# An AdaLN layer on one core: the first score tile of each batch in native fp32, 128 keys wide

**Trace summary.** The page is one execution under the profiler, slowest core; times in us unless marked ns, Lnnn a source line. Parts: engine busy times, 40 slices in busy tenths (PEclk is TensorE's granted clock), DMA queues, the critical chain, the costliest instruction groups (busy, mean ns, idle before and its releaser), DMA issues. The chain is left out here.

```text
span 198.0 us, 3776 instructions
## 1 busy us (share of the span) xinstructions
PE 189.0 (95%) x1237; PEld 162.2 (82%) x1237; DVE 148.9 (75%) x401; ACT 125.7 (63%) x241; POOL 111.0 (56%) x148
## 2 busy tenths in 40 slices
PE   8899999998999999999999999999999999996992
PEld 7798987997598869986998789887989698874681
DVE  1528556974888698797898689768976498997974
ACT  2083465158695869486956875696669648839640
POOL 7425505956576777468837784767666403865000
PEclk9979999999999999999999999999999999999998
DMA  6883190033500003200200011001100110003015
GB/s 192 296 249 120 34 370 28 0 113 120 201 4 0 3 32 96 85 0 3 80 26 2 5 53 53 3 0 53 56 0 2 53 56 1 2 0 106 3 43 171
DMA packets 12359, 13.43 MB, mean 68 GB/s; under 512 B 1930, under 2 KB 11562, under 8 KB 12210
## 3 DMA queue, kind: packets, MB, share of 16 engines
q1 hardware_dynamic: 11076, 11.87, 18.0%
q10 hardware_dynamic: 1264, 1.32, 2.0%
HBM read 8.96 MB, written 4.23 MB: 67 GB/s over the span
## 5 line engine op out<-in xcount | busy, mean ns | idle before, releaser
L494 ACT ACTIVATE relu<-D,relu_bias,w1c 128x512 f32<-128x512 f32 x48 | 33.9, 785 | 6.7 <-PE D L748 6.7
L324 POOL TENSOR_SCALAR xn<-xs,negmean,rstd 128x256 f32<-128x256 f32 x58 | 32.2, 570 | 2.5 <-issue 2.2
L349 POOL TENSOR_TENSOR xs<-xs,y 128x512 f32<-128x512 f32 x15 | 19.3, 1288 | 23.5 <-DVE y L974 23.5
L339 POOL TENSOR_TENSOR h_lo<-h_full,h_hi 128x512 fp32r<-128x512 f32 x16 | 20.5, 1284 | 20.8 <-ACT h_hi L456 20.5
L316 POOL TENSOR_TENSOR rstd<-veps,minus_half 128x4 f32<-128x4 f32 x15 | 15.4, 1026 | 17.0 <-DVE veps L924 16.8
L912 DVE BATCH_NORM_STATS2 stat<-xs 128x6 f32<-128x256 f32 x60 | 21.7, 414 | 3.7 <-DMA xs<-L_attn_x 2.6
L463 ACT ACTIVATE probs<-B,negmax 128x128 f32<-128x128 f32 (+3 forms) x31 | 16.2, 526 | 12.5 <-DVE negmax L948 12.5
L612 PE MATMUL C<-v_hi,pt_lo 128*128 128x256 f32 x80 | 23.3, 291 | 0.0
L614 PE MATMUL C<-v_hi,pt_hi 128*128 128x256 f32 x80 | 22.6, 282 | 0.0
L613 PE MATMUL C<-v_lo,pt_hi 128*128 128x256 f32 x80 | 22.5, 281 | 0.0
L990 DVE SCALAR_TENSOR_TENSOR D<-relu,w2c,D 128x512 f32<-128x512 f32 x30 | 22.3, 745 | 0.1
(11 more groups left out here) (174 smaller groups left out, 532.1 us busy)
## 6 DMA issues: line engine op xcount, KB each, us to landing
xs<-L_attn_x SPq DMA_DIRECT2D x7, 512.0 KB, 3.6
out<-xs SPq DMA_DIRECT2D x14, 256.0 KB, 2.1
gates<-gate_scratch SPq DMA_DIRECT2D x1, 1792.0 KB, 8.3
wmod_sb<-L_wmod SPq DMA_DIRECT2D x2, 256.0 KB, 4.8
wmod_sb<-L_wmod ACTq DMA_DIRECT2D x2, 256.0 KB, 4.7
wmod_sb<-L_wmod SPq DMA_DIRECT2D x1, 512.0 KB, 8.3
xs<-L_attn_x SPq DMA_DIRECT2D x1, 256.0 KB, 2.8
xs<-L_attn_x ACTq DMA_DIRECT2D x1, 256.0 KB, 3.8
```

The source lines that it names most:

```text
L324: pool.tensor_scalar(xn[n][:, i, :], xs[:, b, i, :], negmean[n][:, i:i + 1], rstd[n][:, i:i + 1], ALU.add, ALU.mult).then_inc(xn_p[n], 1)
L339: pool.tensor_tensor(h_lo[:, k, :], h_full[0][:, k, :], f(h_hi[:, k, :]), ALU.subtract).then_inc(h_lo_made, 1)
L349: pool.tensor_tensor(xs[:, b, q, :], xs[:, b, q, :], y[:, q, :], ALU.add).then_inc(x2_p, 1)
L494: act.activation(relu[j][:, :], expand_bank(b, 0)[:, :], ACT.Relu, bias=relu_bias[:, j:j + 1], scale=w1c[:, j:j + 1]).then_inc(relu_a, 1)
```

**Timings so far.**

| what | value |
|---|---|
| median of 3 runs | 199.92 us (199.91 to 201.7) |
| the profiled execution: its time, its span | 200.3 us, 198.0 us |
| PE (TensorE matmul) | 189.0 us busy, 95% of the span |
| PEld (weight load) | 162.2 us, 82% |
| DVE (VectorE) | 148.9 us, 75% |
| ACT (ScalarE) | 125.7 us, 63% |
| POOL (GpSimd) | 111.0 us, 56% |
| granted TensorE clock, mean | 0.988 |

**Computes.**

```python
h = _layernorm(x, axis=-1) * (1 + ca) + sa
q, k, v = h @ WQ, h @ WK, h @ WV
scores = jnp.einsum('bsd,btd->bst', q, k) / sqrt(dk)
scores = jnp.where(causal[None, :, :], scores, -jnp.inf)
x = x + ga * jnp.einsum('bst,btd->bsd', softmax(scores), v)
h = _layernorm(x, axis=-1) * (1 + cb) + sb
s = jnp.einsum('btd,dm->btm', h, Win) + bin_
g = jnp.einsum('btmh,mh->btm', relu(s[..., None] * W1 + b1), W2) + b2
x = x + gb * (jnp.einsum('btm,md->btd', g, Wout) + bout)
```

**Change tried.** The first tile (i = 0) of every batch is computed as native fp32 matmuls, one for each of the two halves of the contraction, 128 keys wide, from an unsplit copy of the first 128 columns of t and from the unsplit h. The other three tiles are as before. ScalarE makes the copy, two activations of 128x128 in each batch, one right behind each t_hi. VectorE's t_lo, which is what lets v overwrite t's bank, waits for that copy as well, and ScalarE's next h_full waits until the first tile of the batch before has been computed.

```diff
+        t_first = sb("t_first", [P, KD, P])
...
             def modulate(n, b, k):
+                if n == 0 and b > 0:
+                    act.wait_ge(sc_pe, NT * (b - 1) + 1)
                 act.wait_ge(xT_pe[n], KD * b + k + 1)
...
                 act.activation(t_hi[:, m, :], A[m][:, :], ACT.Copy).then_inc(t_hi_a, 1)
+                if b > 0:
+                    act.wait_ge(sc_pe, NT * (b - 1) + 1)
+                act.activation(t_first[:, m, :], A[m][:, 0:P], ACT.Copy).then_inc(t_first_a, 1)
...
-                width = max((i + 1) * P, MIN_N)
                 dst = score_bank(b, i)
-                three(dst[:, 0:width],
-                      [lambda k, w=w: w[:, k, i * P:(i + 1) * P] for w in (t_hi, t_lo)],
-                      [lambda k, w=w: w[:, k, 0:width] for w in (h_hi, h_lo)], range(KD), more=True)
+                width = (i + 1) * P
+                if i == 0:
+                    pe.wait_ge(t_first_a, KD * (b + 1))
+                    for k in range(KD):
+                        pe.matmul(dst[:, 0:P], t_first[:, k, :], h_full[0][:, k, 0:P], start=(k == 0), stop=False)
+                else:
+                    three(dst[:, 0:width],
+                          [lambda k, w=w: w[:, k, i * P:(i + 1) * P] for w in (t_hi, t_lo)],
+                          [lambda k, w=w: w[:, k, 0:width] for w in (h_hi, h_lo)], range(KD), more=True)
                 pe.matmul(dst[:, i * P:(i + 1) * P], ident_bf[:, :], mask_bf[:, :], start=False,
                           stop=True).then_inc(sc_pe, 1)
...
             def low_t(b, m):
                 dve.wait_ge(t_hi_a, KD * b + m + 1)
+                dve.wait_ge(t_first_a, KD * b + m + 1)
                 dve.tensor_tensor(t_lo[:, m, :], A[m][:, :], f(t_hi[:, m, :]), ALU.subtract).then_inc(t_lo_d, 1)
```

More of the change, by code:

```diff
@@ L173, in adaln_layer @@
         h_hi_a, h_lo_made = sem("h_hi_a"), sem("h_lo_made")
-        t_pe, t_hi_a, t_lo_d = sem("t_pe"), sem("t_hi_a"), sem("t_lo_d")
+        t_pe, t_hi_a, t_lo_d, t_first_a = sem("t_pe"), sem("t_hi_a"), sem("t_lo_d"), sem("t_first_a")
         v_pe, v_hi_a, v_lo_d = sem("v_pe"), sem("v_hi_a"), sem("v_lo_d")
```

**Predicted.** TensorE's matmul starts were taken to bound the kernel; 0.23 to 0.28 us saved in six or seven of eight batches, about 1.6 us, with the copies free, gave 198.3 us, range 197.4 to 200.1 us.

**Effect.** Change in run time: -1.3%.

The changed kernel takes 197.43 us (median of 17 runs, 196.01 to 199.22) against 199.91 us for the kernel before in the same runs. The ratio is 0.9874, with a 95% interval of 0.9839 to 0.9909: 2.5 us faster, with 1.8 to 3.2 us inside the interval. In every run whose granted clock is on record, its mean was near 1.00, 0.99 or 0.98, and a run at a lower one is longer: the changed kernel's medians are 196.15, 197.41 and 198.96 us. The traces here have spans of 198.0 and 195.0 us.

The account below looks back on a forecast made before the run.

Parts of the forecast that it names:

- TensorE sets the pace, by the distance between matmul starts: In the per-batch step, about 56 to 171 us, TensorE works nearly without a gap; distance between matmul starts sets the pace.
- The tile takes 0.43 to 0.48 us, a gain of 0.23 to 0.28 us: First score tile of each batch on TensorE: 0.43 to 0.48 us as four native fp32 instructions, in place of 0.71 us.
- the price by columns: First tile's native fp32 passes: 0.43 us at 512 columns, so by width 0.11 us at 128 columns.
- the price of a weight load: First tile on TensorE: eight fp32 weight loads of 128 columns in 0.90 us show it can follow at about 0.11 us.
- Six or seven of eight tiles count, as set-up waits take part of the first and VectorE and GpSimd lead the end: Across the eight batches: the tile's gain counts only where TensorE sets the pace, about 1.6 us in sum.
- ScalarE's copies cost nothing: Two 128-column copies per batch, at most 0.36 us each, fall into ScalarE's waits for TensorE, 2.12 us before v.
- The way to the other side, a later t_lo that holds up VectorE and GpSimd, 202.8 us: t_lo up to 0.36 us later per batch delays VectorE's queue and second norm, gain lost; slower by over 1%: chance 0.07.

**Why the prediction was right about the tile and short in its sum.**

The main cause of the measured outcome, 2.5 us faster (ratio 0.9874, 0.9839 to 0.9909), is the shorter first score tile on TensorE: 0.45 us in place of 0.71 us from its first product to the mask, 0.27 us to the next tile, in each of eight batches, 2.16 us in all. With that tile alone, reading the rounded t and without ScalarE's copies, the kernel took 197.54 us (only three runs, 197.08 to 197.63 us) against 197.41 us for the whole change, in runs at a mean granted clock near 0.99, where the kernel before took 199.7 us.

- *TensorE sets the pace, by the distance between matmul starts: right.* The lead over the kernel before, read at each batch's first mask product, grew in every batch, by 0.26 us or more, and was 2.66 us at the last.
- *The tile takes 0.43 to 0.48 us, a gain of 0.23 to 0.28 us: right.* It measured 0.45 us and 0.27 us. Both parts of the estimate were needed, the price by columns and the price of a weight load. With three fp32r products only 128 wide the tile took 0.62 us: six products, each with its weight load, 0.11 us apart. With two native products 256 wide it took 0.86 us, 0.21 us for each of four instructions, twice what they take at 128 columns. Only narrow and native together gave four instructions at 0.11 us.
- *Six or seven of eight tiles count, as set-up waits take part of the first and VectorE and GpSimd lead the end: wrong.* This is the step that failed: it made the sum 1.6 us in place of 2.16 us, which is 0.56 us of the 0.9 us by which the forecast of 198.3 us lay over the measured time. (A little of the 0.56 us is the size of a tile, 0.25 us in the middle of the forecast and 0.27 us measured.) With the copies in every batch and the native tile only in the first and the last, the last batch reached its first mask product 13.84 us behind the batch before it, against 14.12 us with the old tile there, and the rest of the span stayed at 31.9 us. The chain that ended last runs over GpSimd, TensorE, ScalarE and VectorE in its last 29 us, but the whole of it started earlier by what the last tile saved on TensorE, as the unchanged rest of the span shows. That other engines are on the chain does not make slack. The first tile counted too: the same kernel took 17.08 us from that tile's first product to the second batch's first mask product, against 17.33 us with the old tile. In the full change the first tile became 0.25 us shorter, from 0.80 to 0.55 us.
- *ScalarE's copies cost nothing: right in the cost.* With the copies and their waits and the old tile, the kernel took 199.61 us near clock 0.99, against 199.73 us. The copy took 0.27 us, where at most 0.36 us was taken; the wait for v shrank from 2.12 to 1.96 us. That the kernels with the copies end earlier behind the last batch, as told below, was not foreseen.
- *The way to the other side, a later t_lo that holds up VectorE and GpSimd, 202.8 us: didn't occur.* t_lo started at 96.43 us with the copies and at 96.41 us without: VectorE was on another instruction until then.

What stays is 0.3 us of the 2.5 us, less than the interval's half-width of 0.7 us. In the pair of traces, where 3.0 us lie between the spans, it is 0.84 us, and two parts of it can be read.

The first, 0.4 us, lies behind the last batch: from its last mask product to the end of the span it is 32.3 us before and 31.9 us after. VectorE's last two accumulations start 0.95 us apart before and 0.58 us after, with an idle stretch between them that no wait in the trace accounts for. All four traces of kernels without ScalarE's copies have the long distance (0.94 or 0.95 us), all four with the copies the short one (0.58 us), two of these with the old tile in most or all of the batches. So this part goes with the copies and their waits and not with the tile, and the forecast had nothing for it; by what means is open. The granted clock doesn't explain it: in the last 12 us it was 0.95 before and 1.00 after, but with three fp32r products 128 wide it was 1.00 there too and the stretch took 32.3 us, and with native products 256 wide it was 0.96 and the stretch took 31.9 us. Over the first 20 us it was 0.91 both before and after.

The second is the spacing of the attention products, 0.120 us in five batches before and in two after, about 0.1 us per batch. It changed between two executions of one and the same kernel, so it belongs at least in part to the pair of traces. Whether the copies make the closer spacing likelier is open: in batches 3 to 7, counted from 0, it stood in 14 of 20 cases in the four traces with the copies and in 5 of 20 in the four without.

**What to carry to other kernels.**

Price a matmul by two bounds, its columns times its passes and its weight load, and look which one holds it: a split product in three parts lost to native fp32 at 128 columns (0.62 against 0.45 us) and won at 256 (0.71 against 0.86 us). Where one engine's order sets the pace up to the last shared piece of work, count a saving on it in every repeat, the first and last too, unless a row shows the wait that takes it. An added copy on another engine was free here, where the waits behind it (1.12 and 2.12 us) were longer than the copy (0.27 us): read that wait's length, not the engine's busy share.

**What the runs showed of the hardware.**

An fp32r product with 128 columns follows the one before it in 0.11 us, one with 256 columns in 0.12 us: half the columns save under a tenth of the time. The Trainium skill, "TensorE: Matmul & The Clock Gate", section "Back-to-back issue gap", gives about 81 ns for each matmul with its load at 128 columns; with these 4-byte operands it is 0.11 us, and the measurement decides.

Long series of fp32r products with 256 columns ran at one of two spacings, 0.117 or 0.120 us, constant through a series, at a granted clock of 1.00 in both, and the same program had them in different batches in two executions. What chooses between them wasn't found.
